# Where the gathered edge rows of a graph layer are prepared: all ahead of the pipeline, or two blocks ahead and eighteen inside its steps

## The edit

Two blocks (FIRST = 2) are prepared ahead of the pipeline. The other 18 are gathered, measured, scaled, normed and stored inside its steps, one block in each of steps 0 to 5 and then one in two steps, through rings of three slots (`xg`, `g_stats`, `g_mv`, `g_scale`, `g_shift`). The reciprocal root is taken for one block at a time. The splits of the first and second layers of the experts move from ahead of the pipeline into steps 0, 1 and 2. The positions of the edges no longer come from two matmuls but from a constant count less the destination. The parts of the edges' indices are cast on ScalarE instead of VectorE, the transposes of W stand between the one-hot sums, and the load order changes. The sums that pick `dis` of the sources are read in five groups, the last four behind the branch.

```diff
-EARLY = 5
-STATS_K = 5
+FIRST = 2
+LEAD = 5
...
-        xg = sb("xg", [P, K, D])
+        xg = sb("xg", [P, 3, D])
...
+        def staged_in(s):
+
+            if s.known() and s.c < RING:
+                return Rows(None, FIRST + s.c)
+            return rows_of(s, LEAD)
+
+        def stages(s, staging):
+
+            return staging and (s.known() and s.c < RING or s.c % 2 == 0)
+
+        def prepares(s, staging):
+
+            return staging and (s.known() and s.c < RING or s.c % 2 == 1)
...
             pool.wait_ge(s_csrc, 1)
-            for k in range(K):
-                pool.indirect_dma_start(out=xg[:, k, :], out_offset=None, in_=x,
-                                        in_offset=bass.IndirectOffsetOnAxis(ap=csrc[:, k:k + 1], axis=0)).then_inc(s_g[k], 16)
-                if k == 13:
-                    group_rsqrt(0)
-
+            for k in range(FIRST):
+                gather(Rows(None, k))
             for c in range(DC):
                 pool.wait_ge(s_meanc, 1)
-                nc.gpsimd.tensor_tensor(w_nat[:, c, :], w_turned[:, c, :], v_mean, ALU.subtract).then_inc(s_wv, 1)
+                nc.gpsimd.tensor_tensor(w_nat[:, c, :], w_turned[:, c, :], v_mean[:], ALU.subtract).then_inc(s_wv, 1)
+                if c == 1:
+                    for k in range(FIRST):
+                        edge_rsqrt(Rows(None, k))
+            gather(Rows(None, 2))
             rsqrt(0, Tile(None, 0))
             rsqrt(0, Tile(None, 1))
...
@@ GpSimd, inside a step @@
             def step(s, staging):
-                if staging and s.known() and s.c - 1 in (2, 4):
-                    group_rsqrt((s.c + 1) // 2)
                 if s.back(S_GATE).exists():
                     gate(s.back(S_GATE))
                 if s.back(S_STATS).exists():
                     rsqrt(1, s.back(S_STATS))
                 if s.back(-2).exists():
                     rsqrt(0, s.back(-2))
+                if prepares(s, staging):
+                    edge_rsqrt(staged_in(s).plus(1))
+                if stages(s, staging):
+                    indices(staged_in(s).plus(2), LEAD + RING // 2 + 2)
                 if s.back(S_W).exists():
                     residual1(s.back(S_W))
-                if staging and s.c % 2 == 1:
-                    edge_low(rows_of(s, EARLY))
+                if stages(s, staging):
+                    gather(staged_in(s).plus(2))
+                if prepares(s, staging):
+                    edge_low(staged_in(s))
+                if s.known():
+                    if s.c == 0:
+                        first_layer()
+                    elif s.c == 1:
+                        second_layer()
+                    elif s.c == 2:
+                        third_group()
...
@@ VectorE, behind the branch @@
+            def before_loop():
+                shift_x(Tile(None, 0))
+                for g in range(1, K // J4):
+                    dis_of_rows(g)
+                v.tensor_copy(spare_v[:], ones[:, 0:1]).then_inc(s_dscale, 1)
+                shift_x(Tile(None, 1))
+                for c in range(DC):
+                    dve.wait_ge(s_wtH, c + 1)
+                    v.tensor_tensor(wL[:, c, :], w_nat[:, c, :], wH[:, c, :].bitcast(F32), ALU.subtract).then_inc(s_wtL, 1)
+                edge_stats(Rows(None, FIRST))
+                edge_mean_var(Rows(None, FIRST))
+                edge_scale(Rows(None, FIRST))
...
@@ VectorE, inside a step @@
                 def step(s, staging):
-                    if not general and s.known() and s.c < LATE // 2:
-                        edge_stats(K - LATE + 2 * s.c)
-                        edge_stats(K - LATE + 2 * s.c + 1)
+                    if prepares(s, staging):
+                        edge_stats(staged_in(s).plus(1))
                     if s.exists():
                         low1(s)
+                    if prepares(s, staging):
+                        edge_mean_var(staged_in(s).plus(1))
...
-                    if not general and s.known() and s.c in LATE_SCALE:
-                        edge_scale(LATE_SCALE[s.c])
+                    if prepares(s, staging):
+                        edge_scale(staged_in(s).plus(1))
...
@@ ScalarE, at the end of step 0 @@
+            def layers():
+                for c in range(DC):
+                    act.wait_ge(s_w1v, c + 1)
+                    nc.scalar.copy(w1H[:, c, :], w1_nat[:, c, :]).then_inc(s_w1H, 1)
+                act.wait_ge(s_w2, 16 * 10)
+                for c in range(2):
+                    nc.scalar.copy(w2H[:, c, :], w2_nat[:, c, :]).then_inc(s_w2H, 1)
+                nc.scalar.copy(w3[0:3 * G3, :], w2_nat[0:3 * G3, 2, :]).then_inc(s_w3, 1)
```

More of the change, by code:

```diff
@@ L68 @@
 WARM_UP = 14
[L69 to L73, removed]
+DIS_BANK = (7, 3, 0, 1, 2)
+STAGED = (K - LEAD) // 3
+SP_AHEAD = LEAD - 3
 SP_STAGED = STAGED + 1
-assert CH == K and (K - EARLY) % 3 == 0 and K % J4 == 0 and K % STATS_K == 0
-C_ID, C_IOTA, C_UPTO, C_BELOW, C_BASE, C_MASK = 0, 128, 256, 356, 481, 561
-NC_COLS = 564
+PAD_K = 2
+assert CH == K and (K - LEAD) % 3 == 0 and (K - FIRST) % 3 == 0 and K % J4 == 0 and FIRST + RING == LEAD + RING // 2
+C_ID, C_IOTA, C_BASE, C_MASK, C_COUNT = 0, 128, 256, 336, 339
+NC_COLS = C_COUNT + EJ
 def constants():
@@ L239, in build @@
         s_rows = sem("row_starts_ready")
-        s_g = [sem(f"rows_gathered{i}") for i in range(K)]
+        s_g = [sem(f"rows_gathered{i}") for i in range(3)]
+        s_idx = sem("indices_copied"); s_gst = sem("gather_sums"); s_gsc = sem("gather_scale")
         s_gmv = sem("gather_stats"); s_gvar = sem("gather_var"); s_grstd = sem("gather_rstd")
@@ L347, in all_rows @@
         def all_rows(eng, body):
-            with eng.Fori(0, (K - EARLY) // 3) as i:
+            for u in range(3):
+                body(Rows(None, FIRST + u))
+            with eng.Fori(1, (K - FIRST) // 3) as i:
                 regs = registers(eng, i)
                 for u in range(3):
-                    body(Rows(regs, EARLY + u))
+                    body(Rows(regs, FIRST + u))
         block = ctx.enter_context(nc.Block())
@@ L364, in _, with load_x @@
             sp.dma_start(cst[:], consts).then_inc(s_const, 16)
+            sp.dma_start(src_i[:], src.rearrange("(p j) -> p j", p=EP)).then_inc(s_src, 16)
             sp.dma_start(w_nat[:], W.rearrange("(o p) i -> p o i", p=P)).then_inc(s_wts, 16)
+            def load_x(t):
+                slot = t.c % RING
+                if t.at_least(RING):
+                    sp.wait_ge(s_x1, t.number(1 - RING))
+                n = LAST if t.known() and t.c == T - 1 else P
+                sp.dma_start(xr[0:n, slot, :], x[bass.ds(t.number() * P, n), :]).then_inc(s_x[slot], 16)
+            sp.dma_start(b_row[:], b.rearrange("(a k) -> a k", a=1)).then_inc(s_brow, 16)
+            for t in range(2):
+                load_x(Tile(None, t))
             for c in range(DC):
@@ L395, in store_rows @@
                              staged[:, k.slot, :, :].rearrange("p h c -> p (h c)")).then_inc(s_stored[k.slot], 16)
-            for t in range(RING):
+            for t in range(2, RING):
                 load_x(Tile(None, t))
@@ L402, in _ @@
                          staged[0:WIN, 2, :, :].rearrange("p h c -> p (h c)")).then_inc(s_pad_st, 16)
-            for k in range(3):
-                store_rows(Rows(None, k))
+            store_rows(Rows(None, 0))
             sp.wait_ge(s_pad_st, 16)
@@ L434, in step @@
                 def step(s, staging):
[L435 to L438, removed]
+                    if staging and not s.known() and s.c % 2 == 0:
+                        store_rows(rows_of(s, SP_AHEAD))
                     if s.exists():
@@ L442, in step @@
                         general_windows(s) if general else load_window(s, staging and s.c % 2 == 0)
+                    if staging and s.known():
+                        if s.c == 1:
+                            store_rows(Rows(None, 1))
+                        elif 3 <= s.c < 3 + RING:
+                            store_rows(staged_in(s.back(3)))
                     if s.back(STORE_LAG).exists():
@@ L445, in program @@
                 if general:
-                    for k in range(3, EARLY):
-                        store_rows(Rows(None, k))
+                    store_rows(Rows(None, 1))
                     all_rows(sp, store_rows)
@@ L474, in _, with indices, gather, edge_rsqrt @@
             nc.gpsimd.memset(staged[0:WIN, 2, :, D:D + 1], float(-P)).then_inc(s_pad, 1)
[L475 to L482, removed]
+            nc.gpsimd.memset(csrc[:, K:K + PAD_K], 0).then_inc(s_consts, 1)
+            nc.gpsimd.memset(dis_g[:, K:K + PAD_K], 0.0).then_inc(s_consts, 1)
+            pool.wait_ge(s_consts, 8)
+            def indices(k, first):
+                if not k.known():
+                    nc.gpsimd.tensor_tensor(csrc_now[:, k.slot:k.slot + 1], csrc[:, k.column()], csrc[:, K:K + 1],
+                                            ALU.add).then_inc(s_idx, 1)
```

(138 more changed lines are left out.)

283 lines of the change are left out of this document (125 added, 158 removed).

## What the kernel has to compute

```python
deg  = segment_sum(ones, row)              # row: source, col: destination, loops added
dis  = rsqrt(deg)
h    = layernorm(x) @ W.T + b
x    = x + relu(segment_sum((dis[row] * dis[col])[:, None] * h[row], col))
n    = layernorm(x)
comb = weights of the two best experts of n @ Wg + bg   # softmax over the two
y    = relu(n @ W1[e] + b1[e]) @ W2[e] + b2[e]
x    = x + sum_e comb[e] * y[e] + 0.5 * (relu(n @ Ws1 + bs1) @ Ws2 + bs2)
```

## Where the time went without the edit

| what | value |
|---|---|
| time, median of 3 runs | 697.41 us |
| span of the profiled execution | 695.8 us |
| busy: TensorE matmul | 635.4 us (91%) |
| busy: VectorE | 564.8 us (81%) |
| busy: GpSimd | 397.4 us (57%) |
| busy: ScalarE | 348.6 us (50%) |
| chain that ended last, by engine | PE 84%, POOL 7%, DVE 4%, the rest 5% |

### Its profile

One profiled execution on the slowest core, in us unless ns is written; L12 is line 12 of the kernel. 1 busy time (PEld: TensorE's weight loads), 2 busy tenths in 40 slices (PEclk: granted clock), 3 DMA queues, 4 the chain that ended last, 5 costly groups with the idle time before them and its releaser, 6 DMA issues.

```text
span 695.8 us, 14509 instructions
## 1 busy us (share of the span) xinstructions
PE 635.4 (91%) x3671; PEld 550.3 (79%) x3672; DVE 564.8 (81%) x1890; ACT 348.6 (50%) x698; POOL 397.4 (57%) x879
## 2 busy tenths in 40 slices
PE   4552478999999999999999999999999999999986
PEld 4530367888888888888888888888888888888874
DVE  7867699888878888878888887887887888887764
ACT  2115364656556566545555555554554544544531
POOL 2978466665666665665555555555555555555441
PEclk9585599999999999999999999999999999999999
DMA  7277333534434443432332332332332332331111
GB/s 181 95 208 233 107 118 97 158 130 140 148 121 136 167 136 130 153 127 94 120 104 91 121 105 91 110 117 91 110 117 91 107 117 93 104 120 49 40 38 48
DMA packets 45251, 81.12 MB, mean 117 GB/s; under 512 B 10183, under 2 KB 10184, under 8 KB 45220
## 3 DMA queue, kind: packets, MB, share of 16 engines
q1 hardware_dynamic: 43620, 75.55, 34.3%
q0 software_dynamic: 1600, 5.24, 2.6%
HBM read 49.47 MB, written 31.31 MB: 116 GB/s over the span
## 4 chain that ended last, share of the span: by engine, by line
PE 84%; POOL 7%; DVE 4%; issue 2%; SPq 2%; DMA 0%; ACT 0%; DVEq 0%; ACTq 0%; POOLq 0%
PE bank L833 68%; PE bank L827 5%; PE bank L858 5%; POOL xg L508 3%; PE bank L818 3%; PE bank L875 2%; PE bank L876 1%; POOL w2L L494 1%; SPq L368 1%; POOL w_nat L515 1%; DVE g_stats L1049 1%; DVE st L1026 1%; POOL rstd L489 1%; DVE both L1194 0%; POOL g_rstd L482 0%
## 5 line engine op out<-in xcount | busy, mean ns | idle before, releaser
L833 PE MATMUL bank<-wH,split 128*128 128x512 f32 x632 | 212.5, 397 | 0.0
L833 PE MATMUL bank<-w1H,split 128*128 128x296 f32 x632 | 145.5, 304 | 3.7 <-DVE split L1143 3.7
L833 PEld LDWEIGHTS bank<-wH,split 128*128 128x128 f32 x632 | 119.6, 189 | 25.9 <-issue 0.3
L833 PE MATMUL bank<-wL,split 128*128 128x512 f32 x316 | 125.3, 397 | 0.0
L833 PEld LDWEIGHTS bank<-w1H,split 128*128 128x128 f32 x632 | 109.1, 193 | 8.2 <-issue 4.5
L678 ACT ACTIVATE both<-bank,dis 128x512 f32<-128x512 f32 x79 | 54.4, 688 | 113.1 <-PE bank L833 113.1
L546 POOL TENSOR_TENSOR both<-both,xr 128x512 f32<-128x512 f32 x79 | 101.9, 1290 | 2.3 <-ACT both L678 2.3
L489 POOL TENSOR_TENSOR rstd<-ve,half 128x1 f32<-128x1 f32 x158 | 88.1, 557 | 12.3
L833 PE MATMUL bank<-w1L,split 128*128 128x296 f32 x316 | 90.0, 303 | 0.0
L652 ACT ACTIVATE ex<-top 128x1 f32<-128x1 f32 x79 | 23.3, 295 | 132.7 <-DVE top L1161 132.7
L685 ACT ACTIVATE w_nat<-both,shift,rstd 128x512 f32<-128x512 f32 x79 | 64.4, 816 | 34.7 <-DVE shift L1112 34.6
(11 more groups left out here) (174 smaller groups left out, 1403.7 us busy)
## 6 DMA issues: line engine op xcount, KB each, us to landing
win<-edge_rows SPq DMA_DIRECT2D x79, 258.0 KB, 2.7
xr<-in_x_dram SPq DMA_DIRECT2D x78, 256.0 KB, 2.7
out_dram<-both SPq DMA_DIRECT2D x78, 256.0 KB, 2.0
edge_rows<-staged SPq DMA_DIRECT2D x20, 516.0 KB, 3.0
w_nat<-in_L_gnn_W_dram SPq DMA_DIRECT2D x1, 1024.0 KB, 6.1
w_nat<-in_L_ffn_W_dram SPq DMA_DIRECT2D x4, 128.0 KB
w_nat<-in_L_ffn_W_dram SPq DMA_DIRECT2D x1, 512.0 KB
xg<-in_x_dram,csrc POOLq DMA_INDIRECT x20, 3.7
```

The lines of the kernel that those rows point to most:

```text
L833: last = mm(out, l, r, start=(i == 0), stop=(i == len(groups) - 1))
```

## A guess before measuring

TensorE was taken to bound the kernel from about 110 us on, so gain must come before: 19 us earlier start, less 12 to 14 lost before tile 6, leaves 5 to 7; 697.4 - 6 = about 691 us, range 681 to 700.

## Measured

New time over old: 1.053, so slower.

The changed kernel takes 734.71 us (median of four runs; 732.8 to 736.32) against 697.67 us for the one before (four runs; 697.4 to 700.09): a ratio of 1.053, with a 95% interval of 1.0499 to 1.056. It is 37 us slower. The profiled execution has a span of 732.1 us, against 695.8.

A forecast was written before the change was run, and what follows sets the result against it.

The forecast's parts named there:

- The start: Ahead of the pipeline: first transpose near 58 us, 19 earlier, with 18 gathers (25 us) and the weight splits moved.
- The ramp: Steps 0 to 5, before tile 6: GpSimd's added work loses 12 to 14 us, leaving 5 to 7.
- The second layer's splits: GpSimd's added work within steps 0 to 2: up to 7.3 plus some 5 us.
- the transpose at 109.4 us: In the profile before: taken as tile 6's, where the chain settles on TensorE.
- The forecast sum: Whole kernel: 697.4 - 6 = about 691 us.
- The step that failed: Staged steps: VectorE gets some 0.7 us more per step of 7.5, still under TensorE.
- The way to end slower: GpSimd behind through steps 4 to 7, gathers' waits cost 24 staged steps 0.4 us each: 701 us; slower 0.20.
- the gain of 6 us: Before tile 6: what remains of the earlier start after the loss in steps 0 to 5, put at 5 to 7.
- VectorE being near full: Staged steps: the condition under which the gathers' waits break TensorE's full pace by 0.4 us each.

## Looking back

### Why the prediction was wrong

The start was foretold rightly. The estimate was a first transpose near 58 us, 19 us earlier, from 18 gathers of 1.4 us each and the weight splits taken out of GpSimd's way; it came at 57.0 us, 20.5 earlier, and the weight differences that were named as part of the new chain stand on it (2.4 us at 50.8).

The ramp, the way from tile 0 to tile 6, was sized too small. It was to give back 12 to 14 us, through GpSimd's added work in steps 0 to 5, and it gave back all 20.5: 39.5 us became 60.2. The largest single step is the second, 13.4 us where it took 6.2 before, and it is one that was named. GpSimd's shift of the first layer's weights (3.1 us, behind a gather and a block's low part) and ScalarE's casts behind it hold up the next tile's high part. The second layer's splits, put at up to 7.3 and some 5 us, took only 2.5 and 4.7. The steps after it were not priced: each takes 10 to 12 us, because VectorE and GpSimd, each in its own order, wait for one another in turn, for a gather's landing, a root, the gate. With the gather issued early, the block's scale moved to the next step and one-input forms of the scale together, the ramp took 51.9 us; with such forms alone it stayed at 60.0. That shows such waits to be part of it; how the remaining 12 us divide between the splits and the rest was not run. One row was also misread: the transpose at 109.4 us, taken for tile 6, is tile 5's, and tile 6's was at 117.0. The forecast sum does not use this time.

The step that failed is the sentence that in the staged steps (those in which blocks are prepared, behind tile 6 one block in two steps) VectorE "gets some 0.7 us more per step of 7.5, still under TensorE". The work was costed by what such instructions take alone, and compared as a sum of busy time with the step. The main cause of the measured outcome is there: 35.8 of the 36 us by which tile 31 comes later arose in the 25 steps behind tile 6, which went from 188.4 to 224.2 us, and 22 of them went when a collision of VectorE with GpSimd was removed.

Two VectorE instructions per block, on one value per partition, take 1.12 and 1.36 us where their kind takes 0.15 and 0.22. Both have two inputs in SBUF. The first is released by a GpSimd result right behind which GpSimd starts an instruction of 1.3 us, and ends with it; the second follows when GpSimd's next long instruction is due, and ends with that one. With the same values computed by one-input instructions at the same place, 0.20 to 0.27 us each, the 25 steps took 204.6 us and the kernel 710.6; with the tile's own scale and shift changed the same way as well, 202.1 us. With the two instructions moved to another place in their old form they took 0.15 to 0.23 us there, and an instruction of their kind next to them took 1.2 to 1.35.

The price stood in the trace of the kernel before, in its ramp, where the tile's own scale and shift met the same two GpSimd instructions (start us, us):

```profile
92.54 1.28 POOL L546 TENSOR_TENSOR both<-both,xr 128x512 f32<-128x512 f32 x1
...
92.61 1.23 DVE L1042 TENSOR_TENSOR scale<-rstd,self_w 128x1 f32<-128x1 f32 x1
...
100.94 1.37 DVE L1044 SCALAR_TENSOR_TENSOR shift<-mv,scale,self_w 128x1 f32<-128x1 f32 x1
...
101.00 1.29 POOL L552 TENSOR_TENSOR staged<-g_z,staged 128x512 f32<-128x512 f32 x1
```

The Trainium skill states this on the page "SBUF — State Buffer", section "Who interferes with whom": a VectorE instruction with two SBUF inputs contends with a GpSimd instruction that reads SBUF, over a pair of ports that is an exclusive lock, while an instruction with at most one SBUF input outside the two-port modes does not. The trace agrees for GpSimd's long instructions: 1.12 and 1.36 us against 0.20 to 0.27 beside a GpSimd instruction of the same 1.27 to 1.29 us. Beside its short ones nothing of it shows: in the changed kernel 51 executions of the tile's shift, with two inputs in SBUF, lay wholly inside a GpSimd instruction of 0.55 us on one value per partition, and each took 0.22 us, as it does alone.

The load of VectorE was not free either. Before the change it idled about 1.2 us in a step of 7.5 (9.6 us in the 60 us from 140 on, 8 steps), 0.8 of it waiting for TensorE. A block now brings 0.69 us of statistics, 0.17 for mean and variance, a wait of 0.56 us for the root, and the scale, 1.8 us at the least and all of it in one step of two: more than such a gap holds. With the statistics cut to an eighth of the columns (their sums so left incomplete) the 25 steps got 10.1 us back, and the shorter of the two kinds of step fell from 7.9 to the 7.5 us of before. With the collisions gone 13.7 us remained over the old 188.4. That this rest is VectorE's added work and waits fits the shortened statistics; work and wait were not told apart, because the run that removed the one wait brought in another of 0.50 us.

Last, TensorE's idle stretches cost twice. In each of the 13 longer steps of the changed kernel it stood idle for 1.7 to 1.95 us. Behind three of these stretches the granted clock fell to 0.50, the 1.2 GHz level, and the step took 11.1 to 11.2 us in place of 9.5 to 9.7, which is some 5 of the 22 us. Behind the ten others, two of them as long as the longest of these, it stayed at 1.00; what tells them apart is open. Without the collisions it stayed at 1.00 throughout these steps.

The way to end slower that the prediction gave, the gathers' waits costing the staged steps 0.4 us each and 701 us in all, named the right place, too small a size and in the main another cause: the steps lost 1.4 us each, the gain of 6 us set against it was not there, and with the gather issued early the 25 steps still took 224.3 us. What it said of VectorE being near full holds in part.

### What to carry to other kernels

Cost a small VectorE instruction by what runs on GpSimd when it is released, not by its length alone: when it waits for a GpSimd result and has two SBUF inputs, it starts just behind the start of the next GpSimd instruction and, where that is a long one, ends with it (here 1.12 us in place of 0.15). Giving the second input as a per-partition scalar removed this here; moving the instruction only moved the collision to others of its kind. And when work is shifted from a serial start into the steps of a full pipeline, count the idle time that the busiest helper engine has in one step of fixed order, here 1.2 us, not its busy share.

### What the runs showed that was not expected

A waiting VectorE instruction with two inputs in SBUF did not get in between two GpSimd instructions that follow one another. The shift of a block in the changed kernel, begun at 207.60 us, stood beside a GpSimd instruction of 0.19 us that ended at 207.70, and ended at 208.96, with the next one (208.94).

With one-input forms for the block's scale alone the kernel is as fast as with them for the tile's scale too (710.6 and 712.9 us), though in the first of the two kernels the 25 steps behind tile 6 take 2.5 us longer. Behind the staged steps its later steps take 7.43 us in place of 7.51, 3.7 us in all, with a mean of 393 ns in place of 396 for the matmuls of 512 columns. In the first kernel the SBUF tile that the new form needs was declared among the others, in the second last, so other tiles lie at other addresses; whether this is the cause was not tried.
